# Splitting the shift matmuls of a cross-attention around the fourth first-pass matmul

**Profile.** One profiled execution on the slowest core, in us unless ns is written; L12 is line 12 of the kernel. 1 busy time (PEld: TensorE's weight loads), 2 busy tenths in 40 slices (PEclk: granted clock), 3 DMA queues, 4 the chain that ended last, 5 costly groups with the idle time before them and its releaser, 6 DMA issues. The chain is left out here.

```text
span 2175.3 us, 71666 instructions
## 1 busy us (share of the span) xinstructions
PE 1930.7 (89%) x30766; PEld 1442.6 (66%) x30766; DVE 1335.2 (61%) x4204; ACT 1063.2 (49%) x1461; POOL 565.1 (26%) x944
## 2 busy tenths in 40 slices
PE   1599999999999999946997899999999999994697
PEld 0268888888888888833443377777777777773343
DVE  3556666666666666446555567777777777753533
ACT  0135665555665566511222266666666666662232
POOL 4013333333333333300000123333333333330000
PEclk9569999999999999967999599999999999996799
DMA  6111111211112111000000101011010110101000
GB/s 118 50 51 59 66 66 61 72 59 61 70 61 73 60 59 66 10 1 0 0 0 0 43 31 45 31 32 44 31 45 31 36 40 31 45 3 40 0 0 17
DMA packets 35866, 87.59 MB, mean 40 GB/s; under 512 B 15400, under 2 KB 22656, under 8 KB 35568
## 3 DMA queue, kind: packets, MB, share of 16 engines
q1 hardware_dynamic: 35568, 83.17, 12.1%
HBM read 82.25 MB, written 0.92 MB: 38 GB/s over the span
## 5 line engine op out<-in xcount | busy, mean ns | idle before, releaser
L647 DVE CUSTOM_DVE_ANT_0 junk<-psum,hide 112x500 bf16<-112x500 f32 x1536 | 962.3, 671 | 468.1 <-PE psum L437 468.0
L597 ACT ACTIVATE arena<-psum 125x896 f32<-125x896 f32 x768 | 662.6, 915 | 451.0 <-PE psum L465 451.0
L437 PE MATMUL psum<-k_bf,q_blocks_bf 32*112 32x500 bf16 x1536 | 463.3, 413 | 21.5 <-ACT emask L634 12.1
L451 PE MATMUL psum<-q_blocks,arena 32*125 32x224 f32 x6144 | 445.4, 363 | 12.0 <-ACT arena L597 12.0
L482 PE MATMUL psum<-arena 125*32 125x168 f32 x6144 | 336.5, 312 | 0.9 <-ACT arena L597 0.9
L451 PEld LDWEIGHTS psum<-q_blocks,arena 32*125 32x125 f32 x6144 | 311.7, 183 | 14.1 <-issue 13.9
L750 POOL CAST k_bf<-arena 128x500 bf16<-128x500 f32 x192 | 115.1, 600 | 758.3 <-ACT arena L627 758.3
L437 PEld LDWEIGHTS psum<-k_bf,q_blocks_bf 32*112 32x112 bf16 x1536 | 147.4, 124 | 141.8 <-issue 69.9
L524 PE MATMUL psum<-ctxT,w_t 128*128 128x500 f32 x384 | 222.3, 663 | 11.9 <-DMA ctxT<-in_ctx_turned 11.3
L513 PE MATMUL psum<-w_t,ctxT 128*125 128x128 f32 x1536 | 227.2, 293 | 0.2 <-DVE bankmax L647 0.2
L465 PEld LDWEIGHTS psum<-shift_rows,shiftw 32*125 32x125 bf16 x6144 | 225.9, 133 | 0.8
(11 more groups left out here) (195 smaller groups left out, 1819.1 us busy)
## 6 DMA issues: line engine op xcount, KB each, us to landing
ctxT<-in_ctx_turned SPq DMA_DIRECT2D x64, 750.0 KB, 4.3
ctx<-in_ctx SPq DMA_DIRECT2D x32, 750.0 KB
arena<-in_mask_1x1xSxS_ik SPq DMA_DIRECT2D x6, 328.1 KB
w<-in_L_ffn_W SPq DMA_DIRECT2D x3, 512.0 KB
arena<-in_L_ffn_W SPq DMA_DIRECT2D x1, 1024.0 KB, 5.6
arena<-in_L_ffn_W SPq DMA_DIRECT2D x2, 512.0 KB, 7.2
x_rows<-in_x SPq DMA_DIRECT2D x2, 448.0 KB
out_x<-x_rows SPq DMA_DIRECT2D x2, 448.0 KB
```

Of the source, the lines that this page charges most:

```text
L437: pe.matmul(T.psum[0:R2, bank[use], 0:CHUNK], T.qbf[b % 2][rows, 2 * jj:2 * jj + 2, :].rearrange("r a q -> r (a q)"), T.kbf[rows, j, :], s ...
L451: pe.matmul(T.psum[0:KP, g, 4 * S * t:4 * S * t + 4 * S], T.kf[rows, b % 2, at:at + KP], T.qbd[b % 2][rows, :, :].rearrange("r h q -> r (h ...
L597: act.activation(T.probs2[u % 2][0:KP].rearrange("k t (g c) -> k g t c", g=NG)[:, 2 * h:2 * h + 2], T.psum[0:KP, 2 * h:2 * h + 2, 0:8 * S] ...
L647: dve.tensor_tensor_reduce(out=T.junk[0:R2, n % 3, :], in0=T.psum[0:R2, bank["first", n], 0:CHUNK], in1=T.hide[0:R2, layer, CHUNK * j:CHUN ...
```

**Timings so far.**

| what | value |
|---|---|
| median of three runs | 2169.98 us |
| profiled execution, its own time | 2177.03 us |
| its span | 2175.3 us |
| TensorE matmuls busy | 1930.7 us (89%) |
| VectorE busy | 1335.2 us (61%) |
| ScalarE busy | 1063.2 us (49%) |
| 3072 shift matmuls a layer (6144 in all), one | 214 ns |
| 1536 first-pass matmuls, one | 413 ns |

**Reference program.**

```python
scores = jnp.einsum('bhqd,bhkd->bhqk', Qh, Kh) / jnp.sqrt(HEAD_DIM)   # 16 heads of 8
scores = jnp.where(mask == 0, -1e+20, scores)                         # layer 1: 1e-09
weights = jax.nn.softmax(scores, axis=-1)
attn = jnp.einsum('bhqk,bhkd->bhqd', weights, Vh)
```

**Modification.**

`shift` takes a list of row groups. The matmuls of row groups 1, 2 and 3 stay between the third and the fourth first-pass matmul; those of row group 0 are issued behind the fourth, and the last of them signals `scores_ready`. The number of matmuls and their operands are the same.

```diff
-            def shift(u):
+            def shift(u, groups):
                 b = u // 6
                 if u % 6 == 0:
                     pe.wait_ge(mvr_ready, b + 1)
                 for t in range(2):
                     at = KP * (2 * (u % 6) + t)
                     for half in range(2):
-                        for g in (1, 2, 3, 0):
+                        for g in groups:
...
-                ins.then_inc(scores_ready, 1)
+                return ins
...
                     first_pass(c, 4 * half + 2)
                     if 0 <= u < NU:
-                        shift(u)
+                        shift(u, (1, 2, 3))
                     first_pass(c, 4 * half + 3)
+                    if 0 <= u < NU:
+                        shift(u, (0,)).then_inc(scores_ready, 1)
                     if 0 <= u - 1 < NU:
                         weigh(u - 1)
```

**Effect.** About level: a run takes 0.27% more time than it did.

The changed kernel takes 2178.99 us (median of eight runs, 2177.39 to 2180.26) against 2172.37 us for the kernel before in runs beside it: 1.0027 times the time, 95% interval 1.0014 to 1.0040, which is 3.0 to 8.7 us. Half of these runs of the kernel before took 2174.76 us or more, times at which later runs of it show a granted clock of 0.932 to 0.933; against the eleven later runs with the clock of the changed kernel's runs (0.936 to 0.941; median 2170.98 us) the loss is 8.0 us.

What follows compares the result with a forecast made beforehand. TensorE, in program order, sets the pace in the attention stages but waits for VectorE at each half-step's fourth first-pass matmul. Later weighing +15 us and early banks -4 us sum to +11 us: 2181 us, 8 in 10 between 2164 and 2212.

Steps and rivals of the forecast that it cites:

- Nothing to win in front of the wait: Fourth first-pass matmul of a half-step: it waits for VectorE to read its bank, so no TensorE time ahead can be won.
- Half-steps with an early bank would gain 0.05 us: Where the bank is free early, the fourth matmul follows the shift and can come 0.05 us sooner; 77 half-steps, -4 us.
- the rival outcome: Early-bank half-steps more common; overlapping the fourth matmul with group 0's shift saves 0.1 us in half of all: 2151 us; faster 0.14.
- The weighing 0.05 us later: After the fourth first-pass matmul: shift matmuls behind it delay the weighing 0.05 us in four fifths of 384 half-steps, +15 us.
- The total of 2181 us: Whole kernel: +11 us to 2181 us; chances: faster 0.14, within 0.3% 0.33, slower 0.53.
- Exponentials 0.2 us late, mostly hidden: End of the shift: last shift matmul and ScalarE's exponentials start about 0.2 us later, mostly hidden beside the fourth matmul's 0.35 us.
- Lateness in layer 1: Layer 1: late exponentials may add a little time; no size given.

**Why the prediction was right in direction and too large in its terms.**

**The cause.** Moving row group 0's four shift matmuls behind the fourth first-pass matmul makes the weighing (the `weigh` matmuls, next on TensorE) start 0.0216 us later after that matmul's weight load (0.3650 against 0.3434 us), in all half-steps in which the load waits for VectorE. Over 308 such half-steps that is 6.7 of the 7.0 us that the two layers lost over two equal stretches of 168 half-steps each, at a granted clock of 1.00; the timed loss was 0.27%, 5.9 us, and 8.0 us against runs at a like clock. Leaving one of the four ahead of the wait brought the weighing back to 0.3434 us and the stretches to +0.4 us, and sending row group 1's four behind instead moved it to 0.566 us and the kernel to 2257.64 us. In all these kernels the weighing starts 0.071 to 0.072 us ahead of the later of two listed ends, that of the fourth first-pass matmul (before) and that of the last shift matmul (after). So it is the end of the last shift matmul that sets the weighing after the change: four run one after another, their weights loading 0.056 us apart, in a row group that is free beside the 500 columns of the first-pass matmul, and the fourth sticks out past its end.

**Nothing to win in front of the wait: right.** The forecast said that the fourth first-pass matmul waits for VectorE to read a bank, and that fewer matmuls in front of it can't bring it forward. After the change its load still follows VectorE's release by 0.054 us (0.053 before) in 328 of 366 half-steps.

**Half-steps with an early bank would gain 0.05 us: wrong.** In these VectorE has read the bank before the fourth first-pass matmul's turn comes. They were put at a fifth of all; they are about a tenth, nearly all of them the first half-steps of a batch in layer 1. In these the load came 0.006 us sooner behind the third first-pass matmul (0.209 against 0.215 us), and the weighing not at all: 1.388 us after the scores' start in both kernels. The load came sooner, but the fourth matmul did not end sooner. In the kernel before it was:

```profile
1502.93 0.37 PE L437 MATMUL psum<-k_bf,q_blocks_bf 32*112 32x500 bf16 x1
```

In the kernel after:

```profile
1503.49 0.13 PEld L437 LDWEIGHTS psum<-k_bf,q_blocks_bf 32*112 32x112 bf16 x1
...
1503.54 0.37 PE L437 MATMUL psum<-k_bf,q_blocks_bf 32*112 32x500 bf16 x1
...
1503.84 0.16 PEld L482 LDWEIGHTS psum<-arena 125*32 125x32 f32 x8
```

The weighing follows the load by 0.35 us; before, it was 0.34 (1502.89 to 1503.23). The fourth matmul is listed from 1.088 to 1.46 us after the scores' start in both kernels, and the weighing starts 0.07 us ahead of that end (1503.23 and 1503.84). Row group 0 is not what sets the weighing here: its last shift matmul starts 0.182 us before the weighing, and where its end decides, the distance is 0.143. What holds the fourth matmul stays open; with row group 1's shift matmuls sent behind it instead it ended at the same 1.46 us. So the rival outcome, a faster kernel by overlap with row group 0, occurred in no half-step of this kind.

**The weighing 0.05 us later: the mis-sized term.** It measured 0.022 us. The 0.05 was put by judgement: the shift matmuls behind the wait were estimated at 0.07 us apart, from the values matmuls at 0.12, and most of their time as hidden beside the fourth first-pass matmul. They start 0.058 us apart; over three spacings that is 0.04 us less. The forecast of +15 us becomes 0.0216 x about 330 = 7 us. With the gain of 4 us struck out, the sum is the measured one. The two errors partly cancelled, which is why +11 came out and not +15.

**The total of 2181 us: nearer than the terms deserve.** The kernel took 2178.99 us, but 2.4 of the 9.0 us over the 2169.98 us from which the forecast started are those of the kernel before itself, which took 2172.37 us beside it. The chances fitted less well: slower by more than 0.3% had 0.53, and the timed ratio of 1.0027 lies within 0.3%, which had 0.33, though its interval reaches past that.

**Exponentials 0.2 us late, mostly hidden: right.** They start 0.207 us later, while the last shift matmul starts 0.171 us later. Delaying them as much without moving a matmul cost 0.8 us over the two stretches, and the whole kernel took 1.0008 times the time before (0.9997 to 1.0019). Lateness in layer 1, which the forecast feared, moved its stretch by 0.1 us: scores there started up to 0.1 us behind the first-pass matmuls that precede them, but the weighing is timed by the first of these through VectorE (1.534 us after its start, as before), and the delay vanished before it.

The Trainium skill, TensorEngine Tiling (Array Packing), section Key Properties, says that tiles of the array load weights and multiply in parallel, and that a change of tiling mode drains the engine. The trace agrees with the first: 0.022 us in another row group against 0.22 in the same one. It fits the second, as far as these runs go: the weighing always started at the same distance, 0.071 to 0.072 us, from the later of the listed ends of the first-pass and the last shift matmul. But the weighing's weights take all row groups, so it would have to wait for both without such a drain too, and no run here tells the two apart.

**What to carry to other kernels.**

Before moving work past a wait, look at what releases the instruction that waits: if it is another engine, and its release comes last, nothing placed in front of the wait is worth moving for its sake, and what is placed behind it starts only then. With row groups, count the time per group and take the latest end; one matmul more or less can decide whether a group sticks out. And judge a change of 0.3% by intervals between the same two instructions in both traces, at equal clock, where 0.02 us is plain and the total is not.

**What the runs showed of the hardware.**

Consecutive bf16 matmuls in one row group, each with its own weights of 125 columns and 112 columns of data, started 0.058 us apart, and their weights loaded 0.056 us apart (row group 0's four in the changed kernel), although one weight load is listed with 0.132 us and one matmul with 0.217: by these records loads and matmuls of the same row group overlap.

A matmul's signal seems to wait for matmuls issued ahead of it, in other row groups too. With three shift matmuls behind the fourth first-pass matmul the last of them starts at 1.348 us after the scores and is listed until 1.56, yet ScalarE starts at 1.687; the first-pass matmul is listed until 1.60, and ScalarE waiting for it by name starts at 1.696. In the kernel before, ScalarE starts 0.04 us after the listed end of the last shift matmul. In the changed kernel it starts 0.074 us after that end, but 0.096 us after that of the first-pass matmul, as it does where it waits for this one by name (0.097). That the order of completion is the reason was not tested by itself.
